# First stage of a two-block kernel: statistics two batches ahead, the weights' loads in two counts, pair loads behind the eighth group

## The chip, the core and the metric

The program runs on one core of one Trainium2 chip. The metric is the device time of one execution in microseconds (us); the kernel before took 1238.97 us (median of three runs, 1235.32 to 1239.35). A difference of 0.3%, some 3.7 us, is about what such measurements can tell from no change.

The engines are named as in the profile: PE (TensorE, matrix products; PEld its weight loads), DVE (VectorE), ACT (ScalarE), POOL (GpSimd) and SP (SyncE, which here only issues DMAs). ACT issues DMAs of its own too. Each engine works through its instructions in order; semaphores tie them together.

## The reference

The input `x` has 256 x 64 tokens of 128 numbers. First a triangle-style block with residual, then a mixture of eight experts with residual:

```
z   = layernorm(layernorm(x), ln_w, ln_b)
ab  = sigmoid(z @ gate_w + gate_b) * (z @ lin_w + lin_b) * z_mask      # 64 channels
g   = sigmoid(z @ eg_w + eg_b)                                          # 128 channels
blk = einsum('bikc,bkjc->bijc', protein_pair, ab) + einsum('bikc,bjkc->bijc', ab, compound_pair)
x   = x + g * (layernorm(blk, lnc_w, lnc_b) @ as_w + as_b) * z_mask
t   = layernorm(x);  top-2 of 8 experts by softmax(t @ Wr + br)
x   = x + sum of the two chosen experts' (gelu MLP 128 -> 512 -> 128), weighted
```

All of it is float32.

## The kernel before

There are 128 partitions, so the 256 rows make two halves. In the **first stage** 32 groups n of 512 tokens each are worked through (`GROUPS` = 32), four groups to a batch (`XB` = 4), eight batches. For each group:

- SP loads x into one of 16 slots (`load_x`, line 286; 256 KB). From the 17th group on the load waits until the group 16 earlier has been normalised. Behind every second x stands a piece of the first half of `protein_pair` (`pp_piece`, 512 KB, 16 pieces, line 278), behind every fourth two pieces of `compound_pair` (128 KB each, line 295). All go through SP's queue in the order written.
- DVE takes the statistics of a whole batch (`stat_x`, line 684: 16 BN_STATS instructions, then seven short ones, the last of which writes the variance). POOL raises the variance to the power -1/2 (`rs_x`, line 385), DVE makes the shift (`shift_x`, line 707).
- POOL normalises two of the group's four tiles (`norm_x`, line 393), ACT the other two (line 520). The result `zh` has two buffers.
- PE transposes the group (`zT_x`, line 1016), ACT copies it out (line 535), PE projects it (`proj`, line 1024), ACT takes the sigmoids (`sig`, line 537) and stores the gate g to DRAM (`g_store`, 256 KB on ACT's queue), DVE forms ab (`ab_x`, line 717). The projection's PSUM has two buffers, so `proj` of group n waits for `ab_x` of group n - 2.

DVE's order is written out by hand: at step n, if n is a multiple of four, `stat_x` of the next batch; if n leaves two, `shift_x` of the next batch; then `ab_x` of group n - 2. On POOL `rs_x` of the next batch stands behind the first group of each batch. Before the first statistics DVE waits for all 17 loads of weights, which ACT issues and which count on one semaphore (`w_loaded`), prepares the weights and adds PE's bias products to them.

Behind the first stage PE transposes ab (line 1052) and forms the block sums for the first half of the rows (lines 1069 to 1073), which need all pieces of the first pair half and CPz. CPz is zeroed at the program's start (line 661) and filled from the compound pieces behind the last `ab_x` (line 745). The normalisation, the logits, the second half and the experts follow; all of this is released by semaphores of the work ahead of it.

Of the kernel before, what the change touches and what calls it, by code (L numbers as in the profile page):

```python
# [7 lines left out]
ALU = mybir.AluOpType  # L8
# [90 lines left out]
def build(nc, x, pp, cp, z_mask, ln_w, ln_b, lnc_w, lnc_b, gate_w, gate_b, lin_w, lin_b, eg_w, eg_b,  # L99
          as_w, as_b, Wr, br, ffn_g, ffn_b, W1, b1, W2, b2, pairs, out, g_dram, row_dram):  # L100
    with ExitStack() as ctx:
# [11 lines left out]
        CPz = sb("CPz", [P, C, NC])  # L113
# [7 lines left out]
        work = sb("work", [P, 5632])  # L121
# [18 lines left out]
        half = sb("half", [P, XB * TG])  # L140
        xstats = work[:, 5120:5312].rearrange("p (s t v) -> p s t v", s=2, t=XB * TG)
        xmv = work[:, 5312:5392].rearrange("p (v t) -> p v t", v=5)
        xvv, xrs, xsh = (work[:, a:a + 2 * XB * TG].rearrange("p (s t) -> p s t", s=2) for a in (5392, 5424, 5456))
# [45 lines left out]
        class Choice:  # L189
# [51 lines left out]
            "w_loaded v_setup p_setup t_setup cp_loaded cp_done "  # L241
            "x_normP x_normA norm_step x_shift x_stat x_aggr x_var x_rs zT_psum zT_copied proj_done sig_done ab_done "
# [26 lines left out]
        NW = 17  # L269
# [94 lines left out]
        def _(pool):  # L364
# [20 lines left out]
            def rs_x(b, v):  # L385

                pool.wait_ge(s.x_var, b + 1)
                if b >= 2:
                    pool.wait_ge(s.x_normP, XB * (b - 1))
                    pool.wait_ge(s.x_normA, XB * (b - 1))  # L390
                pool.tensor_tensor(xrs[:, v % 2, :], xvv[:, v % 2, :], half[:, :], ALU.pow).then_inc(s.x_rs, 1)

            def norm_x(n, u):
                b = n // XB
                pool.wait_ge(s.x_shift, b + 1)
                wait_reuse(pool, s.zT_psum, n, 2)
                pool.sem_inc(s.norm_step, 1)
                for t in (0, 1):
                    c = u % XB * TG + t
                    v = u // XB % 2  # L400
                    i = pool.tensor_scalar(zh[:, u % 2, t, :], xr[:, u, t, :], xrs[:, v, c:c + 1], xsh[:, v, c:c + 1], ALU.mult, ALU.add)
                i.then_inc(s.x_normP, 1)
# [98 lines left out]
        def _(act):  # L501
# [3 lines left out]
            with nc.allow_non_contiguous_dma(reason="vectors of weights"):  # L505
                loads = [
                    (Wraw[:, 0:C], lin_w), (Wraw[:, C:2 * C], gate_w), (Wraw[:, 2 * C:], eg_w),
                    (colv[:, 0:1], col(ln_w)), (colv[:, 1:2], col(ln_b)),
                    (biases[:, 0:C], row(lin_b)), (biases[:, C:2 * C], row(gate_b)), (biases[:, 2 * C:2 * P], row(eg_b)),
                    (biases[:, 2 * P:], row(as_b)),  # L510
                    (colv[0:C, 2:3], col(lnc_w)), (colv[C:P, 2:3], col(lnc_w)), (colv[0:C, 3:4], col(lnc_b)),
                    (asr[0:C, :], as_w), (asr[C:P, :], as_w),
                    (Mk[:, :].rearrange("p (h j) -> p h j", h=IC), z_mask.rearrange("o (p h) j u -> p (o h) (j u)", p=P)),
                    (Wrs[:, :], Wr), (brb[:, :], row(br).broadcast_to([P, NE])),
                ]
                assert len(loads) == NW
                for dst, src in loads:
                    act.dma_start(dst, src).then_inc(s.w_loaded, 16)

            def norm_x(n, u):  # L520
# [4 lines left out]
                v = u // XB % 2  # L525
# [134 lines left out]
        def _(dve):  # L660
            dve.memset(CPz[:, :, :], 0.0).then_inc(s.v_setup, 1)
            dve.memset(asz[:, :, :], 0.0).then_inc(s.v_setup, 1)
            dve.wait_ge(s.w_loaded, 16 * NW)
            dve.wait_ge(s.v_setup, 2)
            dve.wait_ge(s.p_setup, 15)
            dve.tensor_scalar(Wz[:, :], Wraw[:, :], colv[:, 0:1], None, ALU.mult)
            dve.tensor_scalar(Wneg, Wraw[:, :], colv[:, 0:1], -1.0, ALU.mult, ALU.mult)
            dve.tensor_scalar(lnbm, meanw[:, :], colv[:, 1:2], None, ALU.mult).then_inc(s.v_setup, 1)

            dve.tensor_scalar(asneg[0:C, :], asr[0:C, :], colv[0:C, 2:3], -2.0, ALU.mult, ALU.mult)  # L670
            dve.tensor_scalar(lncm[0:C, :], meanw[0:C, :], colv[0:C, 3:4], 2.0, ALU.mult, ALU.mult)
# [12 lines left out]
            def stat_x(b):

                st, m = xstats[:, b % 2, :, :], xmv
# [10 lines left out]
                dve.wait_ge(s.x_aggr, b * 4 + 1)  # L697
                dve.tensor_scalar(m[:, 0, :], m[:, 1, :], -0.5, None, ALU.mult)

                dve.tensor_tensor(m[:, 3, :], m[:, 2, :], m[:, 2, :], ALU.mult).then_inc(s.x_aggr, 1)  # L700
                dve.wait_ge(s.x_aggr, b * 4 + 2)
                dve.scalar_tensor_tensor(m[:, 1, :], m[:, 3, :], E / 4.0, m[:, 4, :], ALU.mult, ALU.add).then_inc(s.x_aggr, 1)
                dve.wait_ge(s.x_aggr, b * 4 + 3)

                dve.tensor_scalar(xvv[:, b % 2, :], m[:, 1, :], (1.0 + 1e-5) / E, 1e-11, ALU.mult, ALU.add).then_inc(s.x_var, 1)

            def shift_x(b):
                dve.wait_ge(s.x_rs, b + 1)
                if b >= 2:
                    dve.wait_ge(s.x_normA, XB * (b - 1))  # L710
                    dve.wait_ge(s.x_normP, XB * (b - 1))
                sh = xsh[:, b % 2, :]
                dve.tensor_tensor(sh, xmv[:, 0, :], xrs[:, b % 2, :], ALU.mult).then_inc(s.x_aggr, 1)
                dve.wait_ge(s.x_aggr, b * 4 + 4)
                dve.tensor_scalar(sh, sh, 1.0, None, ALU.add).then_inc(s.x_shift, 1)

# [285 lines left out]
        def _(pe):  # L1002
            pe.wait_ge(s.w_loaded, 16 * NW)
            pe.wait_ge(s.p_setup, 15)
            pe.matmul(ps[2][:, 0:NE], meanw[:, :], Wrs[:, :], start=True, stop=True)
            pe.wait_ge(s.v_setup, 3)
# [3 lines left out]
            pe.wait_ge(s.v_setup, 4)  # L1010
# [3 lines left out]
            pe.wait_ge(s.v_setup, 6)  # L1014
# [198 lines left out]
```

## Time and profile before

| | us |
|---|---|
| median of three runs | 1238.97 |
| profiled execution, its own time | 1239.91 |
| its span, first to last instruction | 1238.1 |
| first transposes of the first stage (PE L1021) | 32.34 |
| last `ab_x` of the first stage ends (DVE L724) | 160.98 |
| first `ABT` transposes behind it (PE L1052) | 161.03 |
| block sums of the first half end | about 236.6 |

The time is the profiled execution's; the span leaves 1.8 us outside the first and last instruction. The first stage is the first eighth of the span. Every number below is counted from the span's start. In the windows PEclk is the granted clock of TensorE: 1.00 is 2.4 GHz, 0.50 is 1.2 GHz.

### The profile page before, as it was taken

The page shows a single profiled execution, that of the slowest core. Times are in us where ns is not written, and L with a number is a line of the kernel's source. Part 1 is how long each engine was busy: PE and PEld are TensorE (multiplying, and loading weights), DVE is VectorE, ACT ScalarE, POOL GpSimd, SP SyncE. Part 2 cuts the span into 40 slices and gives each one's busy share as a digit, 9 for nine tenths or more (in the row PEclk, how much of TensorE's full clock was granted, in tenths as well). Part 3 has the DMA queues.
Part 4 walks back from the last instruction along what each step waited for, and adds up shares of the span by engine and source line. Part 5 has one row for each costly group of instructions (what it writes and reads, how often), then busy time and mean ns, then how long its engine had stood idle before and what let it go on. Part 6 is the DMA issues. An engine that isn't in the chain of part 4 may idle for free.

```text
span 1238.1 us, 29423 instructions
## 1 busy us (share of the span) xinstructions
PE 931.0 (75%) x8716; PEld 827.8 (67%) x8717; DVE 687.0 (55%) x2173; ACT 612.9 (50%) x1311; POOL 587.5 (47%) x728
## 2 busy tenths in 40 slices
PE   1566899756495846528248999989999899999995
PEld 1455689645495835412038888888888888888884
DVE  3445320299730179964226666666666666666663
ACT  0545631255310145330036777667677677667773
POOL 1433300144244188588615555555555645555453
PEclk9888875578865568765569999999999999999998
DMA  9773210357100124713221111111111111111000
GB/s 259 216 211 96 71 40 1 103 166 217 58 33 32 43 96 129 216 54 108 71 69 43 43 37 41 37 40 37 36 43 37 42 33 36 39 41 39 23 19 4
DMA packets 103812, 91.63 MB, mean 74 GB/s; under 512 B 20167, under 2 KB 85224, under 8 KB 103772
## 3 DMA queue, kind: packets, MB, share of 16 engines
q1 hardware_dynamic: 75332, 65.17, 18.2%
q0 software_dynamic: 9984, 17.35, 4.1%
q10 hardware_dynamic: 18456, 8.67, 2.5%
q8 instruction: 16, 0.26, 0.1%
q14 instruction: 24, 0.19, 0.0%
HBM read 61.38 MB, written 33.40 MB: 77 GB/s over the span
## 4 chain that ended last, share of the span: by engine, by line
PE 51%; issue 14%; DVE 11%; ACT 5%; SPq 5%; POOL 2%; DVEq 1%; DMA 0%; ACTq 0%; POOLq 0%
PE ps L1160 6%; PE ps L1158 6%; PE ps L1159 6%; PE ps L1179 5%; PE ps L1180 5%; PE ps L1182 5%; PE ps L1073 4%; PE ps L1072 4%; PE ps L1069 3%; ACT AB L655 3%; PE ps L1136 2%; SPq L341 2%; DVE stats L836 1%; ACT AB L654 1%; PE ps L1173 1%
## 5 line engine op out<-in xcount | busy, mean ns | idle before, releaser
L980 DVE TENSOR_TENSOR AB<-AB 128x512 f16<-128x512 f32 x368 | 257.5, 700 | 144.0 <-ACT AB L655 121.5
L493 POOL DMA_INDIRECT out<-B x184 | 192.1, 1044 | 267.9 <-issue 267.9
L654 ACT ACTIVATE AB<-ps 128x512 f32<-128x512 f32 x368 | 223.6, 608 | 107.7 <-issue 86.6
L1179 PE MATMUL ps<-PPb,AB 128*128 x1472 | 243.4, 219 | 0.0
L1180 PE MATMUL ps<-PPb,AB 128*128 x1472 | 243.3, 219 | 0.0
L655 ACT ACTIVATE AB<-ps 128x512 f16<-128x512 f32 x368 | 225.1, 612 | 0.0
L1182 PE MATMUL ps<-PPb,AB 128*128 x1472 | 202.3, 219 | 0.0
L1158 PE MATMUL ps<-B,PPb 128*128 128x256 f16 x736 | 201.2, 273 | 0.3 <-issue 0.2
L1159 PE MATMUL ps<-B,PPb 128*128 128x256 f16 x736 | 201.1, 273 | 0.0
L1160 PE MATMUL ps<-B,PPb 128*128 128x256 f16 x736 | 201.1, 273 | 0.0
L1179 PEld LDWEIGHTS ps<-PPb,AB 128*128 128x128 f16 x1472 | 144.0, 98 | 2.1
L1180 PEld LDWEIGHTS ps<-PPb,AB 128*128 128x128 f16 x1472 | 144.0, 98 | 2.1
L418 POOL TENSOR_TENSOR rs<-vv,half 128x12 f32<-128x12 f32 (+2 forms) x40 | 76.5, 1913 | 134.0 <-DVE vv L860 88.8
L991 DVE SCALAR_TENSOR_TENSOR B<-ps,B 128x128 f32<-128x128 f32 x368 | 111.1, 344 | 28.6 <-PE ps L1182 15.0
L476 POOL TENSOR_SCALAR B<-B 128x128 f32<-128x128 f32 x184 | 113.5, 627 | 25.6 <-DMA B<-row_dram 21.4
L1182 PEld LDWEIGHTS ps<-PPb,AB 128*128 128x128 f16 x1472 | 113.1, 98 | 0.0
L1136 PE MATMUL ps<-Wr_ident,B 128*128 128x128 f32 x184 | 38.8, 293 | 87.5 <-POOL B L476 83.1
L832 DVE BATCH_NORM_STATS2 stats<-B 128x6 f32 (+1 forms) x128 | 19.1, 212 | 149.9 <-ACT B L568 149.9
L642 ACT ACTIVATE B<-ps 128x256 f16<-128x256 f32 x92 | 36.2, 394 | 106.8 <-PE ps L1136 106.1
L1073 PE MATMUL ps<-AB,PPb 128*128 128x64 f32 x256 | 81.2, 418 | 6.5 <-issue 6.5
L568 ACT ACTIVATE B<-ps 128x512 f32<-128x512 f32 x16 | 16.5, 1031 | 139.4 <-PE ps L1073 111.5
L1136 PEld LDWEIGHTS ps<-Wr_ident,B 128*128 128x128 f32 x184 | 18.8, 142 | 96.9 <-POOL B L476 72.4
(238 smaller groups left out, 1812.5 us busy)
## 6 DMA issues: line engine op xcount, KB each, us to landing
PPb<-in_L_conv_protein_pair SPq DMA_DIRECT2D x32, 512.0 KB, 4.8
B<-row_dram SPq DMA_DIRECT2D x92, 136.0 KB
rows<-in_x SPq DMA_DIRECT2D x32, 256.0 KB, 4.5
g_dram<-work ACTq DMA_DIRECT2D x32, 256.0 KB, 2.3
work<-g_dram SPq DMA_DIRECT2D x32, 256.0 KB, 2.8
ABT<-in_x SPq DMA_DIRECT2D x32, 256.0 KB, 3.0
row_dram<-work SPq DMA_DIRECT2D x29, 136.0 KB
out<-B POOLq DMA_INDIRECT x184
```

Of the source, the lines that this page charges most:

```text
L476: i = pool.tensor_scalar(xn[:, u, b, :], Rw[:, u, b, 0:D], Rw[:, u, b, RS:RS + 1], Rw[:, u, b, SH:SH + 1], ALU.mult, ALU.add)
L493: pool.indirect_dma_start(out_rows, bass.IndirectOffsetOnAxis(ap=token[:, u, b:b + 1], axis=0), acc[:, u, b, :], None, bounds_check=last_t ...
L654: act.activation(Hf[:, e, q, :], full, ACT.Gelu, scale=1.0 / SCALE)
L655: act.activation(high[:, q * H:(q + 1) * H], full, ACT.Gelu, scale=1.0 / SCALE).then_inc(h_done[2 * e + q], 1)
L980: dve.tensor_tensor(rest[:, part], Hf[:, e, q, :], high[:, part], ALU.subtract).then_inc(h_parts[2 * e + q], 1)
L1073: i = pe.matmul(o, PPv[:, 1, :, c + d], AB[:, 1, c + d, :], start=False, stop=(d == 1))
L1158: pe.matmul(o, w(0, k), xTp[:, u % 2, 0, :], start=True, stop=False)
L1159: pe.matmul(o, w(0, k), xTp[:, u % 2, 1, :], start=False, stop=False)
L1160: i = pe.matmul(o, w(1, k), xTp[:, u % 2, 0, :], start=False, stop=True)
L1179: pe.matmul(o(b), hk(0, k, b), w(0, k), start=False, stop=False)
L1180: pe.matmul(o(b), hk(1, k, b), w(0, k), start=False, stop=False)
L1182: i = pe.matmul(o(b), hk(0, k, b), w(1, k), start=False, stop=(k == HC - 1 and b == RB - 1))
```

## The change

It touches the first stage alone, in four ways.

1. `stat_x` runs two batches ahead: batches 0 and 1 ahead of the loop, batch n/4 + 2 at step n. Variance, power and shift have four buffers where they had two, half the negated sum (`xnm`) has buffers of its own, and the waits for the reuse of buffers go four batches back.
2. The first eight weight loads (linear, gate and output-gate weights, their norm weights and biases) keep `w_loaded`; the other nine count on `u_loaded`, and the mask is the first of them. On DVE the preparation is cut in three (`weights_z`, `weights_as`, `weights_sum`) and put around the first two batches' statistics. PE's bias products follow in that order.
3. The pieces of `protein_pair` begin behind the ninth group's x (n = 9) and go at two pieces for three groups instead of one for two, 16 in all as before.
4. The zeroing of CPz moves from DVE's start to step 8 of its loop, behind that step's statistics, and the filling waits for it.

The diff, cut to its core:

```diff
-                if u % 2:
-                    pp_piece(0, n // 2)
+                if n >= 8:
+                    for k in range((n - 8) * 2 // 3, (n - 7) * 2 // 3):
+                        pp_piece(0, k)
...
             def rs_x(b, v):
                 pool.wait_ge(s.x_var, b + 1)
-                if b >= 2:
-                    pool.wait_ge(s.x_normP, XB * (b - 1))
-                    pool.wait_ge(s.x_normA, XB * (b - 1))
+                if b >= 4:
+                    pool.wait_ge(s.x_normP, XB * (b - 3))
+                    pool.wait_ge(s.x_normA, XB * (b - 3))
...
                 for dst, src in loads:
                     act.dma_start(dst, src).then_inc(s.w_loaded, 16)
+                loads = [
...
+                for dst, src in loads:
+                    act.dma_start(dst, src).then_inc(s.u_loaded, 16)
...
-            dve.memset(CPz[:, :, :], 0.0).then_inc(s.v_setup, 1)
             dve.memset(asz[:, :, :], 0.0).then_inc(s.v_setup, 1)
-            dve.wait_ge(s.w_loaded, 16 * NW)
...
             stat_x(0)
+            weights_z()
             shift_x(0)
+            stat_x(1)
+            weights_as()
+            weights_sum()
             for n in range(GROUPS + 2):
-                if n % XB == 0 and n // XB + 1 < GROUPS // XB:
-                    stat_x(n // XB + 1)
+                if n % XB == 0 and n // XB + 2 < GROUPS // XB:
+                    stat_x(n // XB + 2)
                 if n % XB == 2 and n // XB + 1 < GROUPS // XB:
                     shift_x(n // XB + 1)
+                if n == 8:
+                    dve.memset(CPz[:, :, :], 0.0).then_inc(s.v_setup, 1)
                 if n >= 2:
                     ab_x(n - 2)
+            dve.wait_ge(s.v_setup, 6)
...
-            pe.wait_ge(s.w_loaded, 16 * NW)
             pe.wait_ge(s.p_setup, 15)
-            pe.matmul(ps[2][:, 0:NE], meanw[:, :], Wrs[:, :], start=True, stop=True)
-            pe.wait_ge(s.v_setup, 3)
+            pe.wait_ge(s.v_setup, 2)
...
+            pe.wait_ge(s.u_loaded, 16 * NV)
+            pe.wait_ge(s.v_setup, 3)
+            pe.matmul(ps[2][:, 0:NE], meanw[:, :], Wrs[:, :], start=True, stop=True)
```

DVE's order at the program's start, first before, then in the changed kernel. Wz, asz and Wr_ident are prepared weights, gbM a small constant for the experts, `work` the statistics.

```order
L681 TENSOR_TENSOR asz<-asz,ps1 64x128
L682 TENSOR_TENSOR Wr_ident<-Wr_ident,ps2 128x8
L729 TENSOR_SCALAR gbM<-Wr_ident 16x8
L730 TENSOR_TENSOR gbM<-Wr_ident 16x8
L732 TENSOR_SCALAR gbM<-gbM 16x8
L691 BN_STATS work<-rows 128x6 x16
```
```order
L739 TENSOR_SCALAR gbM<-Wr_ident 16x8
L740 TENSOR_TENSOR gbM<-Wr_ident 16x8
L742 TENSOR_SCALAR gbM<-gbM 16x8
L676 BN_STATS work<-rows 128x6 x16
L679 TENSOR_TENSOR work<-work 128x16
L680 TENSOR_TENSOR work<-work 128x16
L681 TENSOR_TENSOR work<-work 128x16
L683 TENSOR_SCALAR work<-work 128x16
L685 TENSOR_TENSOR work<-work 128x16
L687 SCALAR_TENSOR_TENSOR work<-work 128x16
L690 TENSOR_SCALAR work<-work 128x16
L705 TENSOR_SCALAR Wz<-ABT,colv 128x256
```

The first batch's statistics stood behind all of the weights' work and now stand ahead of it.

DVE at step 8, where `ab_x` of the sixth group ends and the next statistics begin; `x_loaded` counts the 16 slots of x, and slot 0 is here in its second use.

```order
L724 SCALAR_TENSOR_TENSOR AB<-ps5,Mk,work 128x64 [waits sig_done]
L724 SCALAR_TENSOR_TENSOR AB<-ps5,Mk,work 128x64
L691 BN_STATS work<-rows 128x6 [waits x_loaded12]
L691 BN_STATS work<-rows 128x6 x3
L691 BN_STATS work<-rows 128x6 [waits x_loaded13]
```
```order
L734 SCALAR_TENSOR_TENSOR AB<-ps5,Mk,work 128x64 [waits sig_done]
L734 SCALAR_TENSOR_TENSOR AB<-ps5,Mk,work 128x64
L676 BN_STATS work<-rows 128x6 [waits x_loaded0]
L676 BN_STATS work<-rows 128x6 x3
L676 BN_STATS work<-rows 128x6 [waits x_loaded1]
```

At the same step the statistics wait for the groups 16 to 19 where they waited for 12 to 15.

SP's queue at the start; `rows` is x, B the compound pieces, PPb the pair pieces.

```order
L288 DMA rows<-in_x 128x512
L295 DMA B<-in_L_conv_compound_pair 64x8x64 x2
L288 DMA rows<-in_x 128x512
L278 DMA PPb<-in_L_conv_protein_pair 128x8x128
L288 DMA rows<-in_x 128x512 x2
```
```order
L288 DMA rows<-in_x 128x512
L296 DMA B<-in_L_conv_compound_pair 64x8x64 x2
L288 DMA rows<-in_x 128x512 x4
L296 DMA B<-in_L_conv_compound_pair 64x8x64 x2
L288 DMA rows<-in_x 128x512 x4
L296 DMA B<-in_L_conv_compound_pair 64x8x64 x2
L288 DMA rows<-in_x 128x512
L278 DMA PPb<-in_L_conv_protein_pair 128x8x128
```

The first pair piece moved from behind the second x to behind the tenth.

## Rows read from the trace of the kernel before

**Rows 1.** Waits, 0 to 230 us: total, times, longest.
```profile
...
POOL work L391 <- DVE work L705: 67.0, 8, 24.6
...
PE ps L1021 <- POOL work L401: 47.2, 8, 10.0
```

**Rows 2.** Timeline, the start: start us, duration us, instructions, [idle before <- releaser].
```profile
...
1.71 3.47 DVE L661 MEMSET CPz<- 128x4096 f32 x1 [1.71 <-PEq L1194]
...
9.65 0.67 ACTq L518 DMA_DIRECT2D brb<-in_L_ffn_br  x1
...
16.42 0.35 DVE L666 TENSOR_SCALAR Wz<-ABT,colv 128x256 f32<-128x256 f32 x1 [10.96 <-DMA brb<-in_L_ffn_br]
...
17.95 0.29 DVE L674 TENSOR_SCALAR asz<-AB,colv 64x128 f32<-64x128 f32 x1
...
20.44 0.79 PE L1011 MATMUL ps<-ABT,meanw 64*128 64x128 f32 x2
...
23.42 3.16 DVE L691 BATCH_NORM_STATS2 work<-rows 128x6 f32<-128x128 f32 x16
...
27.78 2.94 POOL L391 TENSOR_TENSOR work<-work,half 128x16 f32<-128x16 f32 x1 [24.57 <-DVE work L705]
...
32.34 1.09 PE L1021 MATMUL ps<-Wr_ident,work 128*128 128x128 f32 x4 [9.97 <-POOL work L401]
```

**Rows 3.** Timeline, the last batch that waited.
```profile
...
131.25 3.18 DVE L691 BATCH_NORM_STATS2 work<-rows 128x6 f32<-128x128 f32 x16
...
135.63 2.90 POOL L391 TENSOR_TENSOR work<-work,half 128x16 f32<-128x16 f32 x1 [6.72 <-DVE work L705]
...
139.48 1.11 PE L1021 MATMUL ps<-Wr_ident,work 128*128 128x128 f32 x4 [5.23 <-POOL work L401]
...
143.80 1.06 PE L1021 MATMUL ps<-Wr_ident,work 128*128 128x128 f32 x4
```

**Rows 4.** Timeline, the last groups of the first stage.
```profile
...
153.29 0.60 PE L1021 MATMUL ps<-Wr_ident,work 128*128 128x128 f32 x4
153.50 0.49 ACT L544 ACTIVATE work<-ps 128x384 f32<-128x384 f32 x1
...
154.02 0.91 DVE L724 SCALAR_TENSOR_TENSOR AB<-ps,Mk,work 128x64 f32<-128x64 f32 x4 [1.26 <-ACT work L544]
...
155.46 0.60 PE L1021 MATMUL ps<-Wr_ident,work 128*128 128x128 f32 x4
...
160.08 0.90 DVE L724 SCALAR_TENSOR_TENSOR AB<-ps,Mk,work 128x64 f32<-128x64 f32 x4 [0.82 <-ACT work L544]
...
161.03 1.09 PE L1052 MATMUL ps<-Wr_ident,AB 128*128 128x128 f32 x8 [1.52 <-DVE AB L724]
```

**Rows 5.** Windows of 10 us: PE, PEld, DVE, ACT, POOL busy; clock; DMA share; GB/s.
```profile
...
0.00:10.00 10.00, 0.00 (x0) 0.01 (x1) 3.74 (x2) 0.00 (x0) 2.43 (x19) 1.00 0.79 203
10.00:20.00 10.00, 3.31 (x8) 2.17 (x8) 1.81 (x8) 1.28 (x1) 0.00 (x0) 1.00 1.16 296
20.00:30.00 10.00, 2.38 (x8) 1.42 (x6) 5.51 (x30) 0.00 (x0) 2.22 (x1) 1.00 1.17 283
```

**Rows 6.** Windows of 2 us, first stage.
```profile
...
30.00:32.00 2.00, 0.00 (x0) 0.00 (x0) 1.21 (x7) 0.83 (x3) 1.36 (x3) 1.00 1.17 239
...
64.00:66.00 2.00, 2.00 (x13) 1.70 (x12) 2.00 (x12) 1.95 (x6) 0.00 (x0) 1.00 1.06 316
...
82.00:84.00 2.00, 1.30 (x7) 0.80 (x5) 1.93 (x12) 1.95 (x6) 0.00 (x0) 1.00 1.12 358
...
108.00:110.00 2.00, 2.00 (x7) 1.47 (x6) 0.00 (x0) 0.00 (x0) 0.00 (x0) 0.50 0.00 0
```

**Rows 7.** Windows of 2 us, stage of the block sums.
```profile
...
170.00:172.00 2.00, 2.00 (x12) 2.00 (x12) 0.00 (x0) 0.00 (x0) 0.00 (x0) 1.00 0.00 0
...
176.00:178.00 2.00, 2.00 (x11) 2.00 (x10) 0.00 (x0) 1.03 (x1) 0.00 (x0) 0.50 0.05 12
```

More of the change, by code:

```diff
@@ L140, in build @@
         half = sb("half", [P, XB * TG])
-        xstats = work[:, 5120:5312].rearrange("p (s t v) -> p s t v", s=2, t=XB * TG)
-        xmv = work[:, 5312:5392].rearrange("p (v t) -> p v t", v=5)
-        xvv, xrs, xsh = (work[:, a:a + 2 * XB * TG].rearrange("p (s t) -> p s t", s=2) for a in (5392, 5424, 5456))
+        xstats = work[:, 5120:5216].rearrange("p (t v) -> p t v", t=XB * TG)
+        xmv = work[:, 5216:5296].rearrange("p (v t) -> p v t", v=5)
+        xnm, xvv, xrs, xsh = (work[:, a:a + 64].rearrange("p (s t) -> p s t", s=4) for a in (5296, 5360, 5424, 5488))
         Mk = sb("Mk", [P, IC * NC])
@@ L268, in build @@
         g4 = g_dram.rearrange("p (n q) -> p n q", n=GROUPS)
-        NW = 17
+        NW, NV = 8, 9
         out_rows = out.rearrange("o i j e -> (o i j) e")
@@ L387, in rs_x @@
                 pool.wait_ge(s.x_var, b + 1)
-                if b >= 2:
-                    pool.wait_ge(s.x_normP, XB * (b - 1))
-                    pool.wait_ge(s.x_normA, XB * (b - 1))
-                pool.tensor_tensor(xrs[:, v % 2, :], xvv[:, v % 2, :], half[:, :], ALU.pow).then_inc(s.x_rs, 1)
+                if b >= 4:
+                    pool.wait_ge(s.x_normP, XB * (b - 3))
+                    pool.wait_ge(s.x_normA, XB * (b - 3))
+                pool.tensor_tensor(xrs[:, v % 4, :], xvv[:, v % 4, :], half[:, :], ALU.pow).then_inc(s.x_rs, 1)
             def norm_x(n, u):
@@ L518, in _ @@
                     act.dma_start(dst, src).then_inc(s.w_loaded, 16)
+                loads = [
+                    (Mk[:, :].rearrange("p (h j) -> p h j", h=IC), z_mask.rearrange("o (p h) j u -> p (o h) (j u)", p=P)),
+                    (biases[:, 2 * P:], row(as_b)),
+                    (colv[0:C, 2:3], col(lnc_w)), (colv[C:P, 2:3], col(lnc_w)), (colv[0:C, 3:4], col(lnc_b)),
+                    (asr[0:C, :], as_w), (asr[C:P, :], as_w),
+                    (Wrs[:, :], Wr), (brb[:, :], row(br).broadcast_to([P, NE])),
+                ]
+                assert len(loads) == NV
+                for dst, src in loads:
+                    act.dma_start(dst, src).then_inc(s.u_loaded, 16)
             def norm_x(n, u):
@@ L524, in norm_x @@
                 wait_reuse(act, s.zT_psum, n, 2)
-                v = u // XB % 2
+                v = u // XB % 4
                 for t in (2, 3):
@@ L696, in stat_x @@
                 dve.tensor_tensor(m[:, 4, :], st[:, :, 2], st[:, :, 5], ALU.add).then_inc(s.x_aggr, 1)
[L697 to L698 removed]
+                dve.wait_ge(s.x_aggr, b * 3 + 1)
+                dve.tensor_scalar(xnm[:, b % 4, :], m[:, 1, :], -0.5, None, ALU.mult)
                 dve.tensor_tensor(m[:, 3, :], m[:, 2, :], m[:, 2, :], ALU.mult).then_inc(s.x_aggr, 1)
[L701 removed]
+                dve.wait_ge(s.x_aggr, b * 3 + 2)
@@ L708, in shift_x @@
                 dve.wait_ge(s.x_rs, b + 1)
[L709 to L714, printed above, removed]
-                dve.tensor_scalar(sh, sh, 1.0, None, ALU.add).then_inc(s.x_shift, 1)
+                if b >= 4:
+                    dve.wait_ge(s.x_normA, XB * (b - 3))
+                    dve.wait_ge(s.x_normP, XB * (b - 3))
@@ new lines, in shift_x, with weights_z @@
+                sh = xsh[:, b % 4, :]
+                dve.tensor_tensor(sh, xnm[:, b % 4, :], xrs[:, b % 4, :], ALU.mult).then_inc(s.x_prod, 1)
+                dve.wait_ge(s.x_prod, b + 1)
+                dve.tensor_scalar(sh, sh, 1.0, None, ALU.add).then_inc(s.x_shift, 1)
+            def weights_z():
+                dve.wait_ge(s.w_loaded, 16 * NW)
+                dve.wait_ge(s.p_setup, 15)
+                dve.tensor_scalar(Wz[:, :], Wraw[:, :], colv[:, 0:1], None, ALU.mult)
+                dve.tensor_scalar(Wneg, Wraw[:, :], colv[:, 0:1], -1.0, ALU.mult, ALU.mult)
+                dve.tensor_scalar(lnbm, meanw[:, :], colv[:, 1:2], None, ALU.mult).then_inc(s.v_setup, 1)
@@ new lines, in weights_as @@
+            def weights_as():
+                dve.wait_ge(s.u_loaded, 16 * NV)
+                dve.tensor_scalar(asneg[0:C, :], asr[0:C, :], colv[0:C, 2:3], -2.0, ALU.mult, ALU.mult)
+                dve.tensor_scalar(lncm[0:C, :], meanw[0:C, :], colv[0:C, 3:4], 2.0, ALU.mult, ALU.mult)
+                dve.tensor_scalar(biases[:, 2 * P:], biases[:, 2 * P:], 2.0, None, ALU.mult)
+                dve.wait_ge(s.v_setup, 1)
+                dve.tensor_scalar(asz[0:C, 0, :], asr[0:C, :], colv[0:C, 2:3], None, ALU.mult)
+                dve.tensor_scalar(asz[C:P, 1, :], asr[C:P, :], colv[C:P, 2:3], None, ALU.mult).then_inc(s.v_setup, 1)
@@ new lines, in weights_sum @@
+            def weights_sum():
+                dve.wait_ge(s.v_setup, 3)
+                dve.wait_ge(s.t_setup, 1)
+                dve.tensor_tensor(Wz[:, :], Wz[:, :], ps[0][:, 0:2 * P], ALU.add).then_inc(s.v_setup, 1)
+                dve.wait_ge(s.t_setup, 2)
+                dve.tensor_tensor(asz[0:C, 0, :], asz[0:C, 0, :], ps[1][0:C, 0:E], ALU.add)
+                dve.tensor_tensor(asz[C:P, 1, :], asz[C:P, 1, :], ps[1][C:P, 0:E], ALU.add)
+                dve.tensor_tensor(Wrs[:, :], Wrs[:, :], ps[2][:, 0:NE], ALU.subtract).then_inc(s.v_setup, 1)
```

37 lines of the change are left out of this document (7 added, 30 removed).

## The prediction

> **What bounds the kernel now.** I read the waits of the stretch that the change touches first, then its timeline, then windows for DMA and the granted clock. The waits say that one chain rules the first stage: POOL waits for DVE's variance eight times, 67.0 us in all, and PE waits for POOL's normalised groups eight times, 47.2 us [rows 1]. The reader should see in the timeline why. Each batch's statistics stand on DVE behind the `ab_x` that need PE, so PE has run dry by the time they are through: statistics at 131.25, power at 135.63 for 2.90 us, transposes at 139.48 after 5.23 us idle [rows 3]. The idle time costs twice. Behind it the clock is 0.50 (window 108 to 110 us), and the first group takes from 139.48 to 143.80, 4.32 us [rows 3, 6], where a group without a wait takes 155.46 - 153.29 = 2.17 us [rows 4]. From the transposes of group 0 at 32.34 to those of group 25 at 139.48 the stage went at 107.1/25 = 4.29 us a group [rows 2, 3], twice that pace. The last `ab_x` ends at 160.98, and PE goes on at 161.03 [rows 4].
>
> What follows is released by semaphores and holds no time of its own, so what the first stage loses the program loses. The block sums behind it don't care in which clock state they are entered: 12 matmuls in 2 us at clock 1.00 and 11 at 0.50, with PEld busy the whole 2 us in both [rows 7].
>
> **The change part by part.**
>
> *The start.* Now the statistics of batch 0 begin at 23.42 because DVE waits until 16.42 for the last of 17 loads and then prepares weights [rows 2]. Moved ahead of that, they wait for the fourth x: 1.05 MB of x, 0.26 of compound pieces and some 0.2 of weights, 1.5 MB, which the first 10 us' 203 GB/s [rows 5] bring by about 8 us, or 9.5 with issue and the last tiles. Chain behind it: 1.2 us to the power (26.58 to 27.78), 2.94 us of power, 0.4 of shift: 14. Statistics of batch 1 take 23.42 to 27.78, 4.36 us: 18.4. Then `weights_as`; its loads land as now at about 16.4, so it need not wait: 1.1 us (five of the eight instructions of 16.42 to 18.24). PE's products and the sums take from 20.44 to the next statistics at 23.42, 3.0 us, and the router's product now stands among them, 0.6: 23.1. PE's transposes start at about **23.5** where they started at 32.34 [rows 2]: 9 us earlier. If x or the weights land 2 us later, 25.5.
>
> *The batches.* POOL's power finds its variance a batch old, so the 5.23 us gap goes. What comes next is DVE: a batch's statistics still block `ab_x` for 4.36 us, and PE, with two PSUM buffers, can project only two groups ahead of `ab_x`. I count from a statistics block's start: 4.36 + 0.9 (one `ab_x`) until PE may project again, then 1.9 for this projection, 2.17 for the next, and 154.92 - 153.50 = 1.4 from its end to the end of its `ab_x` [rows 4]; then the next block starts. That is **10.7 us a batch**, between 4 x 2.17 = 8.7 if PE never waits and 4 x 4.29 = 17.1 now. PE idles some 2 us in it. A gap of 5.23 us drops the clock [rows 3, 6]; whether one of 2 does, no row shows.
>
> *The memset of CPz* takes 3.47 us and lay at 1.71, hidden behind the loads [rows 2]. At step 8 nothing covers it unless x is late there: 3.5 us on the path, or 0.
>
> *The x loads.* DVE now waits for x two batches ahead, and behind that wait on its queue stand the `ab_x` on which PE waits. The last group's x must have landed for the last statistics block, at step 20. By then the queues have carried 32 x (8.4 MB), the compound pieces (2.1), 15 pair pieces (7.9), weights (0.3) and, on ACT's queue, the gates of 18 groups (4.7): 23.3 MB. SP's queue full, the core moved 296 and 283 GB/s from 10 to 30 us, the worst 2 us of them 239, and with gate stores beside x and fewer compound pieces up to 358 [rows 5, 6]. I take 300, since it is nearest to the long windows and the mix gets a little easier. With 2.0 MB by 10 us, the last x lands at 10 + 21.3/0.300 = **81 us**; at 240 GB/s at 99, at 358 at 69.5.
>
> The Trainium skill (Trainium Kernel Development and Optimization, Key Constraints) says that DMAs issued from SP, ACT and POOL run on the same 16 engines and interleave. If the stores went beside the loads instead, the last x would land at 10 + 16.6/0.300 = 65. By that rule putting pair loads behind x only changes the order; the DMA share of 1.12 with both queues at work agrees [rows 6].
>
> *The pair pieces* end right behind the last x, by some 84 us, long before the block sums ask. SP's wait for a slot's reuse keeps pair and compound pieces behind it in the queue, but the norms run ahead of it. The power's reuse wait, now four batches back, is long fulfilled. These I put at nothing. The filling of CPz stays behind the last `ab_x`, beside PE's transposes, as before.
>
> *The sum.* Transposes at 23.5; `ab_x` of the second group ends at about 23.5 + 1.1 + 4.3 + 2.2 + 1.4 = 32.5, and the fourth batch's statistics begin. The fifth at 43.2, the sixth (with the memset) at 57.4, the seventh at 68.1, the eighth at 78.8; its last x is wanted 2.4 us in, at 81.2, and lands at 81. So both ends meet. Statistics end at 83.2, one `ab_x` 84.1; then PE does 12 groups without a block, 12 x 2.17 = 26.0 (28.2 if the first runs at 1.2 GHz; I take the middle), and 1.4: the stage ends at **112.6**, 48.4 us before 160.98. 1239.9 - 48.4 = 1191.5 for the profiled execution; the median lies 0.9 lower: 1190.6, say **1191 us**.
>
> **The rivals.**
>
> *The blocks are covered* (PE never waits, 8.7 us a batch). It needs 340 GB/s, which the 316 and 358 of two windows with stores speak for and the 283 and 296 speak against [rows 5, 6]. The eighth block at 32.5 + 3.5 + 4 x 8.7 = 70.8, the end at 70.8 + 4.4 + 0.9 + 26.0 + 1.4 = 103.5: 57.5 us, **1181**. Chance 0.10.
>
> *Each batch starts at 1.2 GHz*: the 2 us gap, or a wait for x in it, is enough to drop the clock. Then a batch costs 10.7 + 2.15 = 12.85, the eighth block starts at 87.4 and the stage ends at 122.3: 38.7 us, **1200**. Chance 0.10. The Trainium skill (TensorE: Matmul & The Clock Gate, HAM oscillation) tells of just this, a kernel in which each wait for DMA let the clock fall so that every burst began cold. The trace agrees for gaps of 5.23 us [rows 3, 6] and shows none that is shorter and regular.
>
> *DMA binds* at the 239 GB/s of the worst window. The last x lands at 99, and 2 + 0.9 + 28.2 + 1.4 behind it the stage ends at 131.5: 29.5 us, **1209.5**. Chance 0.15.
>
> *Only the start moves*: the batches stay chained by something that I overlook, and the 9 us are all, **1230**. It would be the change not doing what it says. Chance 0.03.
>
> *Slower: the clock never rises in the stage.* Busy alone doesn't raise it: PE was busy all of 176 to 178 us at 0.50 [rows 7]. With 4.32 us a group the stage ends at 23.5 + 1.1 + 32 x 4.32 + 1.4 = 164.2, and some 0.5 us of the memset shows: 3.7 us later than now, **1242.7**. It decides from 4.2 us a group on, where the 9 us from the start are used up. Against it speaks that the present kernel does reach 2.17 us a group behind a first slow one [rows 3, 4]. Chance 0.04.
>
> **How the numbers follow.** The forecast, 1191, has the remaining 0.58. The range goes from the covered blocks to slow DMA, 1181 to 1211; outside it lie the last two cases and about half of slow DMA, less than 0.2. A difference of 0.3%, 3.7 us, is what a measurement can tell from none. All cases but the last are faster by more, 0.96; the last lies on that line, 0.02 for the same and 0.02 for slower.
>
> **What would show it.** Start: PE's first transposes at 23 to 26 us. Batches: POOL's wait for DVE's variance gone from the top of the waits, PE waiting for `ab_x` instead, statistics blocks about 11 us apart. Loads: the last x landing near 81 us, and DVE waiting little or not at all for x. Clock: 1.00 from the second group on. End: `ab_x` at 108 to 117 us, and from there to the end of the span as long as before, 1077 us. It would be wrong if DVE waited for x at every block, if PE stood at 0.50 through the stage, or if the later stages took longer.

## The result, and the profile after

The changed kernel took **1187.79 us** (median of 8 runs, 1184.77 to 1189.37) where the kernel before took 1239.16 (median of 8 runs beside it): a ratio of **0.9585**, 95% interval 0.9569 to 0.9602. That is 51.4 us less; 1191 had been predicted, with a range of 1181 to 1211. The profiled execution took 1190.46 us, 2.7 us above that median, with a span of 1188.3 us.

Waits, 0 to 190 us, of the changed kernel (engine, line, releaser: total us, times, longest), the answer to [rows 1]:

```profile
...
POOL work L402 <- PE ps L1038: 26.7, 7, 9.3
...
PE ps L1046 <- DVE AB L734: 9.7, 3, 6.0
...
POOL work L392 <- DVE work L690: 11.2, 2, 8.0
...
DVE work L676 <- DMA rows<-in_x: 3.0, 1, 3.0
```

Of the two lines of [rows 1], PE's wait for POOL is gone, and POOL's wait for the variance, 67.0 us in eight waits before, is 11.2 in two, both ahead of PE's first transposes. POOL now waits for PE to free its buffer, and PE waits for `ab_x`. The profile puts two more gaps of PE, 1.86 us each, down to ACT's copy of the transposes (L541). By the code it was `ab_x` there too: the projection at 64.14 needs the copy that was done at 61.83, and the first `ab_x` behind the statistics ended just before it. DVE waited for x once, 3.0 us, at the very start.

Timeline of the changed kernel (start, duration, instructions, [idle before <- releaser]), the answer to [rows 2 to 4]:

```profile
...
7.58 2.42 DVE L676 BATCH_NORM_STATS2 work<-rows 128x6 f32<-128x128 f32 x12 [2.96 <-DMA rows<-in_x]
...
11.20 2.98 POOL L392 TENSOR_TENSOR work<-work,half 128x16 f32<-128x16 f32 x1 [8.00 <-DVE work L690]
...
23.26 1.97 PE L1038 MATMUL ps<-Wr_ident,work 128*128 128x128 f32 x8 [0.85 <-DVE Wr_ident L725]
...
25.06 3.19 PE L1046 MATMUL ps<-Wz,work 128*128 128x256 f32 x8
...
31.76 3.18 DVE L676 BATCH_NORM_STATS2 work<-rows 128x6 f32<-128x128 f32 x16
...
42.52 3.18 DVE L676 BATCH_NORM_STATS2 work<-rows 128x6 f32<-128x128 f32 x16
...
47.65 3.47 DVE L755 MEMSET CPz<- 128x4096 f32 x1 [0.79 <-issue]
...
51.96 3.38 PE L1046 MATMUL ps<-Wz,work 128*128 128x256 f32 x8 [6.01 <-DVE AB L734]
...
58.84 3.18 DVE L676 BATCH_NORM_STATS2 work<-rows 128x6 f32<-128x128 f32 x16
...
64.14 1.97 PE L1046 MATMUL ps<-Wz,work 128*128 128x256 f32 x8 [1.86 <-ACT work L541]
...
69.60 3.18 DVE L676 BATCH_NORM_STATS2 work<-rows 128x6 f32<-128x128 f32 x16
...
80.36 3.18 DVE L676 BATCH_NORM_STATS2 work<-rows 128x6 f32<-128x128 f32 x16
...
111.56 0.90 DVE L734 SCALAR_TENSOR_TENSOR AB<-ps,Mk,work 128x64 f32<-128x64 f32 x4 [0.82 <-ACT work L550]
112.34 1.95 DVE L762 COPY CPz<-B 64x2048 f32<-64x2048 f32 x1
...
112.52 1.09 PE L1069 MATMUL ps<-Wr_ident,AB 128*128 128x128 f32 x8 [1.52 <-DVE AB L734]
```

PE's first transposes stand at 23.26. An ordinary batch takes 69.60 - 58.84 = 10.76 us, with one PE gap of 1.86 us behind the statistics block. The batch with the memset takes 58.84 - 42.52 = 16.32, with a gap of 6.01 us. The last `ab_x` ends at 112.46 where it ended at 160.98: the first stage is 48.5 us shorter. Behind it the span has 1188.3 - 112.5 = 1075.8 us, where the kernel before had 1077.1.

Windows of the changed kernel (stretch, length, busy PE, PEld, DVE, ACT, POOL, clock, DMA share, GB/s), the answer to [rows 5 to 7]:

```profile
...
10.00:20.00 10.00, 3.22 (x7) 1.72 (x7) 7.27 (x42) 2.81 (x5) 4.96 (x4) 1.00 1.14 289
...
40.00:50.00 10.00, 5.95 (x34) 4.98 (x32) 7.80 (x31) 7.52 (x18) 5.99 (x9) 0.90 1.14 346
...
48.00:50.00 2.00, 0.00 (x0) 0.00 (x0) 2.00 (x1) 0.00 (x0) 0.00 (x0) 0.50 1.12 353
50.00:52.00 2.00, 0.04 (x1) 0.07 (x1) 2.00 (x7) 0.00 (x0) 0.00 (x0) 0.50 1.11 373
52.00:54.00 2.00, 2.00 (x5) 1.64 (x6) 0.80 (x6) 0.00 (x0) 0.00 (x0) 0.50 1.18 317
54.00:56.00 2.00, 2.00 (x11) 1.69 (x10) 0.10 (x1) 0.62 (x2) 0.00 (x0) 0.79 1.16 217
...
64.00:66.00 2.00, 1.86 (x9) 1.64 (x10) 0.97 (x6) 0.00 (x0) 0.00 (x0) 1.00 1.17 337
...
70.00:80.00 10.00, 8.14 (x47) 6.95 (x46) 6.91 (x39) 7.71 (x19) 5.59 (x10) 1.00 0.76 230
...
170.00:172.00 2.00, 2.00 (x12) 2.00 (x11) 0.00 (x0) 0.78 (x1) 0.00 (x0) 0.50 0.00 0
```

Two things are to be seen. The clock stays at 1.00 in a batch with a 1.86 us gap (64 to 66) and falls to 0.50 within the 6 us gap (48 to 52), and PE's work behind it starts at 0.50 (52 to 54). And the loads were done sooner than predicted: the queues moved 289 to 346 GB/s in the six windows from 10 to 70 us, and 230 in the one behind, which they left part empty. The block sums run at 0.50 with 12 matmuls in 2 us, as many as at 1.00 before [rows 7].

### The profile page after: what moved, and what is told of

It is laid out like the page before. It is cut to its first block, busy times and chain, and to the rows that moved or that the text cites. A ratio compares the mean times of both kernels' runs of the same rounds, so it can differ in the third digit from the quotient of the medians.

```text
span 1188.3 us, 29421 instructions
## 1 busy us (share of the span) xinstructions
PE 916.2 (77%) x8716; PEld 817.4 (69%) x8717; DVE 686.5 (58%) x2173; ACT 611.9 (51%) x1311; POOL 589.7 (50%) x728
## 4 chain that ended last, share of the span: by engine, by line
PE 55%; issue 15%; DVE 14%; ACT 6%; SPq 5%; POOL 3%; DMA 1%; DVEq 1%; ACTq 0%; POOLq 0%
PE ps L1177 6%; PE ps L1175 6%; PE ps L1176 6%; PE ps L1197 5%; PE ps L1196 5%; PE ps L1199 5%; PE ps L1090 5%; PE ps L1089 4%; PE ps L1046 4%; PE ps L1086 3%; ACT AB L661 3%; PE ps L1153 3%; SPq L342 2%; ACT AB L660 2%; DVE stats L853 1%
## 5 line engine op out<-in xcount | busy, mean ns | idle before, releaser
L477 POOL TENSOR_SCALAR B<-B 128x128 f32<-128x128 f32 x184 | 117.8, 649 | 24.5 <-DMA B<-row_dram 19.6
```

The lines of the kernel that those rows point to most:

```text
L477: i = pool.tensor_scalar(xn[:, u, b, :], Rw[:, u, b, 0:D], Rw[:, u, b, RS:RS + 1], Rw[:, u, b, SH:SH + 1], ALU.mult, ALU.add)
```

## The experiments

They ran on other chips than the two kernels above, and there the kernel before took 1236.95 to 1249.46 us. So ratios, and the times at which the first stage ends, are compared. "Stage end" is the start of DVE's filling of CPz, 112.34 in the timeline above. It is read from one profiled execution of each kernel and can scatter by about 1 us: DVE's first wait for x was 2.6 to 3.5 us in five runs whose starts do not differ. The span behind the stage was 1081.9 to 1085.7 us on the chip of most runs, so times and stage ends do not move quite alike. The theory was that four terms make up the gain: the lookahead (batches paced by DVE's statistics block), the split of weights (the start), the pair pieces behind x, and, as a loss, the moved memset.

### The changed kernel again

> The changed kernel once more, as the measure for the other runs of this chip. Both theories: 0.9585 of the kernel before, the first stage ends at 112 to 113 us, statistics blocks 10.8 us apart.

1201.09 us where the kernel before took 1248.69 on that chip: 0.962 (0.9606 to 0.9635). The stage ended at 112.03; the memset batch took 58.53 - 42.18 = 16.35 us. The comparisons below start from 112.03. The 1197.2 us span leaves 1085.2 behind the stage, 9 us more than on the first chip: there the chips differ, not in the stage.

### Zeroing CPz at the start again

```diff
...
+            dve.memset(CPz[:, :, :], 0.0).then_inc(s.cpz_set, 1)
             dve.memset(asz[:, :, :], 0.0).then_inc(s.v_setup, 1)
...
-                if n == 8:
-                    dve.memset(CPz[:, :, :], 0.0).then_inc(s.v_setup, 1)
...
-            dve.wait_ge(s.v_setup, 6)
+            dve.wait_ge(s.cpz_set, 1)
```

> The changed kernel with the zeroing of CPz back at DVE's start, ahead of all else there. My theory: at step 8 the memset costs its own 3.47 us and, since PE then stands still for 6.0 us and its clock falls, another 2.1 us for a first group at 1.2 GHz; both go, the spacing of the statistics blocks there falls from 16.3 to 10.8 us, and the kernel takes 1182 us (5.6 less than 1187.8). At the start DVE waits 2.96 us for x anyway, so nothing is paid there. Rival A, only the memset's own time goes: 1184.3. Rival B, the memset covered a wait for x at step 8: DVE waits for x there, 1187 to 1188.

1194.28 us, ratio 0.9556 (0.954 to 0.9572); stage end 107.39. Its timeline:

```profile
...
1.71 3.47 DVE L667 MEMSET CPz<- 128x4096 f32 x1 [1.71 <-PEq L1210]
...
32.35 3.18 DVE L677 BATCH_NORM_STATS2 work<-rows 128x6 f32<-128x128 f32 x16
...
43.12 3.18 DVE L677 BATCH_NORM_STATS2 work<-rows 128x6 f32<-128x128 f32 x16
53.89 3.17 DVE L677 BATCH_NORM_STATS2 work<-rows 128x6 f32<-128x128 f32 x16
64.65 3.18 DVE L677 BATCH_NORM_STATS2 work<-rows 128x6 f32<-128x128 f32 x16
```

The batch that held the memset, 43.12 to 53.89, now takes 10.77 us, like the others. So the memset cost 5.6 us at step 8 rather than the 3.47 that it lasts. The timeline of the changed kernel says what the 5.56 are: PE's gap grew from 1.86 to 6.01, 4.15 us, and the projection behind it took 3.38 where it takes 1.97 at full clock, 1.41. The block at 32.35 stands 0.9 us later than in the run above (31.41), so the stage won 4.6 net. The expectation had put nothing on the start; DVE's wait for x did shrink, from 2.58 to 0.60 us, and most of the 0.9 is PE's first projection, 3.78 us for 3.24. The intervals of the two ratios lie apart.

### The memset in two halves

```diff
-                if n == 8:
-                    dve.memset(CPz[:, :, :], 0.0).then_inc(s.v_setup, 1)
+                if n in (8, 12):
+                    dve.memset(CPz[:, n * 8 - 64:n * 8 - 32, :], 0.0).then_inc(s.v_setup, 1)
...
```

> The changed kernel with the memset of CPz in two halves, at the steps 8 and 12. My theory: 2.1 of the 5.5 us that the memset costs are the clock's, since PE idles 6.0 us and restarts at 1.2 GHz; with two idle times of about 4 us either both still drop the clock, and the two blocks are stretched by 4.6 us each, 9 us in all and a stage end near 116, or neither does, and they are stretched by 2.4 each, stage end at 111.6. Rival: the clock has no part in it, the sum stays 5.5 and the end 112.3.

A single execution, so without an interval: 1201.86 us; stage end 113.92, 1.9 later than with one memset. Its timeline, and its windows behind the second half:

```profile
...
46.96 1.76 DVE L755 MEMSET CPz<- 128x2048 f32 x1 [0.37 <-issue]
...
49.57 2.55 PE L1046 MATMUL ps<-Wz,work 128*128 128x256 f32 x8 [3.88 <-DVE AB L734]
...
61.42 1.76 DVE L755 MEMSET CPz<- 128x2048 f32 x1 [0.37 <-ACT work L534]
...
64.03 3.34 PE L1046 MATMUL ps<-Wz,work 128*128 128x256 f32 x8 [3.88 <-DVE AB L734]
```

```profile
...
62.00:64.00 2.00, 0.00 (x0) 0.00 (x1) 2.00 (x7) 0.00 (x0) 0.00 (x0) 1.00 1.12 364
64.00:66.00 2.00, 1.97 (x6) 1.62 (x7) 0.86 (x6) 0.00 (x0) 0.00 (x0) 0.61 1.15 344
66.00:68.00 2.00, 2.00 (x9) 1.63 (x8) 0.07 (x1) 0.60 (x2) 0.00 (x0) 0.53 1.11 231
```

The two batches took 14.45 and 14.47 us, 3.7 more than an ordinary one each, 7.4 together against 5.6 for the memset in one piece. A half adds 2.02 us of gap (3.88 instead of 1.86), and 2.0 twice is the 4.1 of the whole. The other 1.7 us of each half are PE's slower work behind the gap: the clock fell behind each of them, the projections took 2.55 and 3.34 us instead of 1.97, and the transposes behind them 1.06 and 0.95 instead of 0.60. Behind the whole memset this cost 1.4, once. So two halves are dearer by the clock. Neither figure of the expectation came: it had 4.6 a batch with the clock falling and 2.4 without, 2.2 for the clock, and the clock fell and cost 1.7.

### Statistics one batch ahead

```diff
-                if n % XB == 0 and n // XB + 2 < GROUPS // XB:
-                    stat_x(n // XB + 2)
+                if n % XB == 0 and 0 < n // XB < GROUPS // XB - 1:
+                    stat_x(n // XB + 1)
```

> The changed kernel with the statistics in the loop one batch ahead, as before; the new start, loads and memset stay. My theory: the lookahead carries most of the gain. From the transposes of group 1 (at about 24.4 us here, 39.29 before) the stage takes the 121.7 us it took before, up to 3.5 more for the memset: it ends at 146 to 150 us, and the kernel takes 1221 to 1225 us, with POOL's waits for the variance back at the top. Rival: the start and the order of the loads carry the gain, and the lookahead only moves a wait; then 1195 us or less.

1234.23 us, ratio 0.987 (0.9847 to 0.9893); stage end 147.73, 35.7 later. A wait of its first stage and a piece of its timeline:

```profile
...
POOL work L392 <- DVE work L690: 50.6, 8, 8.5
```

```profile
...
84.12 3.18 DVE L676 BATCH_NORM_STATS2 work<-rows 128x6 f32<-128x128 f32 x16
...
92.34 1.12 PE L1038 MATMUL ps<-Wr_ident,work 128*128 128x128 f32 x4 [5.23 <-POOL work L402]
101.10 3.18 DVE L676 BATCH_NORM_STATS2 work<-rows 128x6 f32<-128x128 f32 x16
```

This is the old loop with the new start: 17.0 us a batch, and the same 5.23 us gap as in [rows 3]. The lookahead carries about 36 of the 48.5 us. The memset costs next to nothing here, as its batch (50.06 to 67.21) takes 17.15 us; so the 36 are what the lookahead gives after the memset that it uncovers has been paid.

### All weights ahead of the first statistics

```diff
-            stat_x(0)
             weights_z()
-            shift_x(0)
-            stat_x(1)
             weights_as()
             weights_sum()
+            stat_x(0)
+            shift_x(0)
+            stat_x(1)
```

> The changed kernel with DVE's preparation of all weights ahead of the first statistics, as before; the order of the loads stays. My theory: PE's first transposes go back from 23.3 to about 32.3 us, nothing behind takes the 9 us up since DVE's and PE's pace sets the stage and not the arrival of x: 1197 us. Rival: the arrival of the last x sets the stage's end, so that a later start is absorbed in part: 1189 to 1193 us.

1212.85 us, ratio 0.9711 (0.969 to 0.9731); stage end 126.82, 14.8 later where 9 had been expected. Its timeline:

```profile
...
29.92 1.09 PE L1038 MATMUL ps<-Wr_ident,work 128*128 128x128 f32 x4 [9.66 <-POOL work L402]
...
33.01 2.91 POOL L392 TENSOR_TENSOR work<-work,half 128x16 f32<-128x16 f32 x1 [3.19 <-DVE work L690]
...
36.88 1.12 PE L1038 MATMUL ps<-Wr_ident,work 128*128 128x128 f32 x4 [5.88 <-POOL work L402]
...
41.21 1.06 PE L1038 MATMUL ps<-Wr_ident,work 128*128 128x128 f32 x4
```

The transposes start 7.1 us later than in the changed kernel on this chip (22.86). The rest is a second wait that I had not priced: on POOL the power of batch 1 stands ahead of group 1's norm, and it waits for the second batch's statistics, so PE idles 5.88 us and takes 41.21 - 36.88 = 4.33 us for the next group, twice the usual. A window of that group:

```profile
...
38.00:40.00 2.00, 2.00 (x7) 1.55 (x6) 0.00 (x0) 1.88 (x2) 0.89 (x2) 1.00 0.82 250
```

7 matmuls in 2 us is the pace of 0.50, 13 that of 1.00 [rows 6], but the granted clock reads 1.00. So the slow group is measured; that the clock made it slow is not shown. The split of the weights hides the first two statistics blocks, not only the first. The time rose by 11.8 us, less than the stage, since the span behind the stage is 2.7 us shorter in this run.

### Pair pieces behind every second x again, and behind all of x

```diff
-                if n >= 8:
-                    for k in range((n - 8) * 2 // 3, (n - 7) * 2 // 3):
-                        pp_piece(0, k)
+                if u % 2:
+                    pp_piece(0, n // 2)
```

> The changed kernel with the pair pieces behind every second x from the first on, as before. My theory: the queue moves the same bytes, and only the first sixteen groups' x land later: by its bytes the eighth x at about 18 to 19 us where it is wanted at 16.9, the twelfth at 26.5 where it is wanted at 25.6. That costs 2 to 4 us at the start and nothing after it: 1190 to 1192 us. Rival A: x is late at every block, over 1200 us. Rival B: the order doesn't matter at all, 1188 us.

1202.65 us, ratio 0.963 (0.9616 to 0.9644); stage end 116.15, 4.1 later. Its wait for x:

```profile
...
DVE work L675 <- DMA rows<-in_x: 6.0, 5, 2.4
```

All five waits lie in the first two statistics blocks (2.40 us at 7.11, the last ahead of 19.40). Behind them x is never late, and from the fourth block on a batch without the memset takes 10.76 us as in the changed kernel. So the order of the pair pieces is worth what the first eight groups of x gain, and nothing afterwards. It shows in the trace alone: the interval of this ratio overlaps that of the changed kernel (0.9606 to 0.9635).

The opposite, with all 16 pieces behind the last x:

```diff
-                if n >= 8:
-                    for k in range((n - 8) * 2 // 3, (n - 7) * 2 // 3):
-                        pp_piece(0, k)
...
             for n in range(GROUPS):
                 load_x(n, n % XS)
+            for k in range(16):
+                pp_piece(0, k)
```

> The changed kernel with all 16 pair pieces behind the last x. My theory: from the third batch on no x is waited for in the changed kernel (DVE waits 3.0 us for x in all, at the start), so x that come still earlier gain nothing: the stage ends at 112 us and the time is the same within 0.2%; the pieces end by about 95 us, ahead of the block sums. Rival A: the pair pieces still delay the x or the gate stores, a gain of 3 us or more. Rival B: the pieces come too late for the block sums, and the time is longer.

1199.86 us, ratio 0.9607 (0.9593 to 0.9622); stage end 113.19. The median landing of an x load fell to 4.5 us from 6.2 on this chip, and the stage didn't get shorter. (It is 1.2 us longer, 0.7 of that in DVE's first wait for x, ahead of all pair pieces in both kernels.) The interval overlaps that of the changed kernel. Once past the start, the arrival of x does not bind the changed kernel.

### Statistics in smaller portions

All three have the memset at the start, and so start from the stage end 107.39 and 10.77 us a batch. The first takes the statistics of one group at each step; the second also moves the power and the shift one step later; the third takes two groups at the first and two at the second step, with power and shift as in the changed kernel. The diffs are cut; the second is shown against the first.

```diff
...
-                if n % XB == 0 and n // XB + 2 < GROUPS // XB:
-                    stat_x(n // XB + 2)
+                if n // XB + 2 < GROUPS // XB:
+                    stat_x(n // XB + 2, [n % XB])
```

> The changed kernel with the memset at DVE's start and the statistics taken group by group: one group's four BN_STATS at every step of DVE's loop, still two batches ahead, the short instructions behind the fourth. My theory: what sets the pace of 10.8 us a batch is that a block of 4.3 us holds up the ab products while PE may project only two groups ahead; the engines themselves allow 8.7. Without blocks the stage ends 10 us earlier than with the memset at the start alone (107.4 us), at 97 to 99 us, some 15 us less than the changed kernel. Rival A: x can't come that fast (939 KB a group in 2.17 us would be 433 GB/s, and the trace shows about 340), DVE waits for x by several us in all, and the stage ends at 100 to 105. Rival B: DVE, with some 8.3 us of work a batch, is the bound itself; no gain over 107.

1189.1 us, ratio 0.9525 (0.9512 to 0.9538); stage end 102.15, a batch 9.62 us.

```diff
...
-                if n % XB == 1 and n // XB + 1 < GROUPS // XB:
+                if n % XB == 2 and n // XB + 1 < GROUPS // XB:
                     rs_x(
...
-                if n % XB == 2 and n // XB + 1 < GROUPS // XB:
+                if n % XB == 3 and n // XB + 1 < GROUPS // XB:
                     shift_x(n // XB + 1)
```

> The kernel with the statistics group by group and the memset at the start, and in it POOL's power of the next batch one group later (ahead of the batch's third group) and DVE's shift one step later. In the run before it the batches were 9.6 us apart, since POOL waited 1.9 us in each for the variance and PE 0.74 us for POOL. My theory: without that wait PE alone sets the pace, 8.7 us a batch; the stage ends at 96 to 98 us where it ended at 102.1, and the time is 4 to 6 us less than that run's, 0.948 to 0.950 of the kernel before. Rival: x doesn't come faster than this (by its bytes at 340 GB/s the last x lands at 73 us, just when it would be wanted), DVE waits for x by 3 us or more, and the stage ends at 99 to 102.

1177.42 us, on a chip where the kernel before took 1236.95: ratio 0.9513 (0.949 to 0.9536); stage end 101.94, a batch about 9.5 us.

```diff
...
-                if n % XB == 0 and n // XB + 2 < GROUPS // XB:
-                    stat_x(n // XB + 2)
+                if n % XB in (0, 1) and n // XB + 2 < GROUPS // XB:
+                    stat_x(n // XB + 2, [n % XB * 2, n % XB * 2 + 1])
```

> The changed kernel with CPz's zeroing at DVE's start and the statistics of a batch in two halves of two groups, at the first and the second step of each four; power behind the second step and shift at the third stay where they are. The two kernels with one group per step ran a batch in 9.6 and 9.5 us, and both had POOL or PE waiting for a variance or a shift that came late. If that late variance was all that stood between them and the uncovered pace, then here, where it is there a batch ahead as in the changed kernel, POOL's waits for the variance go and a batch takes 8.7 to 9.2 us: the first stage ends at 96 to 99 us, ratio 0.946 to 0.950. Rival: the DVE work between the ab_x stops PE whatever its portion, since a half of 2 us still delays an ab_x by more than the two PSUM buffers cover; then a batch takes 9.6 to 10.3, PE waits for ab_x twice in a batch, and the stage ends at 102 to 106, ratio 0.951 to 0.955.

1191.32 us, ratio 0.9537 (0.9521 to 0.9553); stage end 103.25. The waits of the first stage, in the same order:

```profile
...
POOL work L392 <- DVE work L693: 22.1, 8, 8.0
...
PE ps L1039 <- POOL work L402: 4.4, 6, 0.7
...
DVE work L677 <- DMA rows<-in_x: 1.0, 2, 0.8
```

```profile
...
POOL work L402 <- DVE work L703: 23.6, 8, 5.6
...
PE ps L1039 <- POOL work L402: 3.0, 6, 0.9
...
DVE work L677 <- DMA rows<-in_x: 1.5, 1, 1.5
```

```profile
...
POOL work L402 <- DVE work L703: 14.2, 6, 4.1
...
PE ps L1047 <- DVE AB L737: 5.3, 4, 2.3
...
DVE work L677 <- DMA rows<-in_x: 4.0, 4, 1.4
```

None reached the 96 to 99 us that I had expected if no block of statistics holds up PE, and each has another wait in the way. With one group per step the variance comes late: POOL waits about 1.9 us a batch for it and PE 0.74 for POOL. With power and shift moved behind it, the shift is late instead. Both stage ends lie in the range of the rival by which x comes too late, but not for its reason: DVE waited 1.0 and 1.5 us for x in all, at the start.

With two halves POOL still waits for the shift but PE hardly for POOL, and the batches without a wait for x took 9.3, 9.4 and 9.5 us (blocks at 30.98, 40.30, 49.68; 60.90, 70.44). In two of the later batches DVE waited for x, and PE behind it for 1.90 and 2.31 us, 1.4 and 1.8 more than in others of that kind (0.43 and 0.63). Without these two gaps the stage would have ended near 100, by estimate. The pace lies between those of the two theories on record (8.7 to 9.2 and 9.6 to 10.3); the stage end and the ratio lie in the rival's ranges.

The intervals of the first two kernels overlap, so which of them is better stays open. Both beat the kernel before by 4.8 to 4.9%, and the changed kernel by 1.0% (0.962 to 0.9525, on one chip) and by 0.7% (0.9585 to 0.9513, on chips that run the kernel before alike). Of the 1.0% the memset's old place alone gives 0.7 (0.9556), the portions the rest.

## Why the prediction came out, point by point

**What bounds the kernel: right.** One batch ahead brings back the chain, its 5.23 us gap and 17 us a batch.

**The start: right.** 23.26 for 23.5. The reason holds too: with all weights first it is 29.92. That this order also hides the second batch's statistics was not in the prediction, nor in the expectation of that experiment, which fell nearly 6 us short.

**The pace of a batch: right.** 10.76 for 10.7, by the step in which PE waits for an `ab_x` behind the statistics block. The open question, whether a gap of some 2 us drops the clock, is settled for 1.86 us: the granted clock stayed at 1.00. The rival at 1200 us falls with that for the ordinary batches.

**The memset: the term that was mis-sized.** 3.5 us was its duration; it cost 5.56, since its 3.47 us and 0.79 of idle time ahead of it came on top of the statistics block, and the gap of 6.01 us let the clock fall. The rival's mechanism was thus at work in one batch out of eight. The prediction had the rows for it, 5.23 us with the clock at 0.50, and didn't put the block and the memset together. The Trainium skill (TensorE: Matmul & The Clock Gate, HAM oscillation) tells of waits that let the clock fall so that the next burst starts cold. The trace agrees for the gap of 6.01 us, behind which PE starts at 0.50, and shows none of it at 1.86; behind 3.88 us PE started at 1.00, and the clock fell while it worked.

**The loads: mis-sized too, and it cost nothing.** 300 GB/s was taken, and the six windows from 10 to 70 us had 317 on average. The last x was issued at 67.8 and, by the median landing of 6.3 us, was there at about 74, by estimate, rather than 81. So the two ends did not meet: it was wanted 2.4 us into the block at 80.36, almost 9 us later. The Trainium skill (Trainium Kernel Development and Optimization, Key Constraints) has DMAs of different queues run interleaved on the same 16 engines. From this the prediction drew that another order of loads only changes what waits, and two runs bear that out: pair pieces last made x land 1.7 us sooner and left the time alone; pieces early made DVE wait 6.0 us for x in the first two blocks and the stage 4.1 us longer. The rule itself they do not test, as both change the order within SP's queue alone.

**The sum.** The fourth batch's block stands at 31.76 for 32.5 (-0.7); the four batches from there to the eighth block took 48.6 us for 46.3 (+2.3, of which the memset is 2.1); from there to the end it took 32.1 for 33.8. Of these -1.7, 1.1 had been put on a group at 1.2 GHz that did not come, and the rest is PE's last twelve groups: 25.4 us for 26.0, since the transposes of the first two were done ahead of the block's end. Together 112.46 for 112.6. The errors cancelled: that the end of the stage is closer than its terms is luck. The profiled execution came out at 1190.5 for 1191.5, since the rest of the span was 1.3 us shorter; the median lies 2.7 below the profile here and not 0.9, and these 1.8 us are more than half of the 3.2 between 1187.8 and 1191.

**The parts.** Undone one at a time, the lookahead costs 35.7 us, the weights' split 14.8, the order of pairs 4.1, and the memset's old place gains 4.6: 50.0 for the 48.5 of the stage. By the stage ends they nearly add up. By the medians on that chip they do not: 33.1, 11.8, 1.6 and -6.8 make 39.7, where the change gains 47.6 there. The parts are not independent (the memset costs nothing without the lookahead), and no run separates this from the scatter of the later stages. The order, the lookahead first and the split second, is the same by both. The memset is the part of the change that works against it.

## What to carry to other kernels

Work that is moved into an engine's loop costs what it adds to the wait that already stands at that place: sum the two, and ask from traces with gaps of that length if the clock of the bounding engine then falls. When a loop works further ahead, its start has more steps that must be done before the first useful work, such as a second batch's statistics and power here; look for each of them in every engine's order, not for the first one alone. A block cut into portions helps until what is derived from it comes late, and once the pace has risen the loads are the next to be late.

## What the runs showed of the hardware that I had not expected

The granted clock stayed at 1.00 over gaps of 1.86 us that came every 10.8 us, and fell with gaps of 3.88 and 6.01 us. With 6.01 us it fell inside the gap (0.50 from 48 us on). Behind 3.88 us the windows show 0.61 to 0.70 and then 0.50 to 0.53, with PE at work again: there it fell after the gap, not in it.

At the start of these traces the granted clock and PE's pace disagree. The first projection of the changed kernel took 3.19 us (25.06) where a later one takes 1.89, and the run with all weights first had 7 matmuls in 2 us at 38 to 40 us, the pace of 0.50, while the clock reads 1.00 in both places. A reading of 1.00 ahead of the first fall is to be held against the matmuls' durations.

With gate stores on ACT's queue beside the loads on SP's, the core moved 306 to 346 GB/s in the 10 us windows of the changed kernel from 30 to 70 us, and 373 in one of 2 us (50 to 52). From 10 to 30 us, ahead of the first store, it was 289 and 295, much as the 296 and 283 of the kernel before [rows 5].

Two chips agree on the first stage of the changed kernel within 0.4 us (112.34 and 112.03) and differ by 9 us in the rest, 1076 and 1085. By the medians the kernel before is 9.5 us slower on the second chip and the changed kernel 13.3, so the ratio of the same kernel reads 0.9585 and 0.962. The 3.8 us between the two do not arise in the first stage; where they do is not shown.
